# Two places for the turned contexts, and new orders of the same work on five engines

## The diff under test

`ctxT` becomes two tiles by the pair's parity, and both its writers wait for the gate and state products of one pair further back. The tile `mean_part` is dropped: that product is written into `y_rest`, and the difference goes in place; `ones_rows` shares the tile of `earlier_raw`. The orders of GpSimd, ScalarE, VectorE and TensorE within a turn are changed. During setup, one addition takes its 1.0 from a column in place of a constant.

```diff
-        xT, ctxT, h1T = ([sb(f"{n}{part}", [P, C, 2, SEQ], f32r) for part in "hl"] 
-                                for n in ("xT", "ctxT", "h1T"))
+        xT, h1T = ([sb(f"{n}{part}", [P, C, 2, SEQ], f32r) for part in "hl"] 
+                                for n in ("xT", "h1T"))
+
+        ctxT = [[sb(f"ctxT{part}{p}", [P, C, 2, SEQ], f32r) for part in "hl"] for p in range(2)]
...
-        mean_scaled, mean_part, y_rest = sb("mean_scaled", [P, 2]), sb("mean_part", [P, 2, D]), sb("y_rest", [P, 2, D])
-        ones_rows, sign_row = sb("ones_rows", [P, P]), sb("sign_row", [P, D])
+        mean_scaled, y_rest = sb("mean_scaled", [P, 2]), sb("y_rest", [P, 2, D])
+        ones_rows, sign_row = earlier_raw, sb("sign_row", [P, D])
...
 # GpSimd
             def turn(t, par):
+                if exists(t - 2):
+                    await_event(pool, dve_ve1, 1, t - 2, 1)
+                    await_event(pool, dve_in, 1, t - 3, 1)
+                    await_event(pool, dve_gate, 1, t - 3, 1)
+                    scale(t - 2, ve1, rs1, rs1_done)
                 copy_ids(t + 2, par)
...
                 if exists(t - 2):
-                    await_event(pool, dve_ve1, 1, t - 2, 1)
-                    await_event(pool, dve_in, 1, t - 3, 1)
-                    await_event(pool, dve_gate, 1, t - 3, 1)
-                    scale(t - 2, ve1, rs1, rs1_done)
-                if exists(t - 2):
...
-                gather(t + 2, par)
                 if exists(t - 3):
                     await_event(pool, dve_ve2, 1, t - 3, 1)
...
                     nc.gpsimd.tensor_tensor(state_low[:], state_in[:], state_high[:].bitcast(fp32),
                                             ALU.subtract).then_inc(state_lows, 1)
+                gather(t + 2, par)
                 if exists(t - 3):
                     await_event(pool, dve_scaled, 1, t - 3, 1)
-                    nc.gpsimd.tensor_tensor(mean_part[:], sign_row[:].unsqueeze(1).to_broadcast([P, 2, D]),
+                    nc.gpsimd.tensor_tensor(y_rest[:], sign_row[:].unsqueeze(1).to_broadcast([P, 2, D]),
...
-                    nc.gpsimd.tensor_tensor(y_rest[:], h1[:], mean_part[:], ALU.subtract).then_inc(pool_rest, 1)
+                    nc.gpsimd.tensor_tensor(y_rest[:], h1[:], y_rest[:], ALU.subtract).then_inc(pool_rest, 1)
...
 # ScalarE
-                        await_event(act, pe_o, 1, pair - 1, 1)
-                        await_event(act, pe_gate, 1, pair - 1, 1)
-                        await_event(act, pe_state, 1, pair - 1, 1)
-                        nc.scalar.copy(ctxT[0][:], ctx_feat[:]).then_inc(act_ctxT, 1)
+                        await_event(act, pe_o, 1, pair - 2, 1)
+                        await_event(act, pe_gate, 1, pair - 2, 1)
+                        await_event(act, pe_state, 1, pair - 2, 1)
+                        nc.scalar.copy(ctxT[1 - par][0][:], ctx_feat[:]).then_inc(act_ctxT, 1)
...
                 exponentials(2)
+                move_probsT(3)
                 if exists(t + 1):
...
-                move_probsT(3)
                 exponentials(3)
...
+                move_ctx(t - 1)
                 move_probsT(5)
-                move_ctx(t - 1)
+                move_block(t - 3, h1T[0], g3, pe_h1T, pe_ffn, act_h1T)
                 exponentials(5)
-                move_block(t - 3, h1T[0], g3, pe_h1T, pe_ffn, act_h1T)
                 move_probsT(6)
...
 # VectorE
                     norm_stats(t - 2, h0[par], dve_h0, stats1, dve_st1)
+                if exists(t - 2):
+                    await_stats(t - 2, dve_st1, rs1_done)
 
                 maxima(0)
                 if exists(t - 2):
-                    await_stats(t - 2, dve_st1, rs1_done)
+                    norm_moments(stats1, mv1, ve1, dve_mv1, dve_ve1, t - 2)
...
-                if exists(t - 2):
-                    norm_moments(stats1, mv1, ve1, dve_mv1, dve_ve1, t - 2)
-                invert_sums()
+                if exists(t):
+                    await_event(dve, pe_v, 1, t, 1)
+                    await_event(dve, pe_pv, 1, t - 2, 1)
+                    nc.vector.tensor_tensor(
+                        v_wide[par][:, :, :, HD:VROW].rearrange("p b a (i w) -> p (b a) i w", w=VW)[:, :, :, 0:HD],
...
                 maxima(1)
                 low_features(t + 1, xT, g3, act_x, pe_v, dve_xlo)
+                invert_sums()
...
-                if exists(t):
-                    await_event(dve, pe_v, 1, t, 1)
-                    await_event(dve, pe_pv, 1, t - 2, 1)
-                    nc.vector.tensor_tensor(
-                        v_wide[par][:, :, :, HD:VROW].rearrange("p b a (i w) -> p (b a) i w", w=VW)[:, :, :, 0:HD],
...
-                maxima(3)
                 if exists(t - 3):
                     await_stats(t - 3, dve_st2, dve_scaled)
...
                     norm_moments(stats2, mv2, ve2, dve_mv2, dve_ve2, t - 3)
+
+                maxima(3)
...
                 normalise_context()
+                sums(4)
 
                 maxima(5)
-                sums(4)
+                if exists(t - 1):
+                    await_event(dve, act_ctxT, 1, t - 1, 1)
+                    await_event(dve, pe_gate, 1, t - 3, 1)
+                    await_event(dve, pe_state, 1, t - 3, 1)
+                    nc.vector.tensor_tensor(ctxT[1 - par][1][:], ctx_feat[:], ctxT[1 - par][0][:].bitcast(fp32),
+                                            ALU.subtract).then_inc(dve_ctxlo, 1)
                 if exists(t + 1):
                     split_low(q_low, g0, bq_col, q_high, act_qhi, dve_qlo)
-                if exists(t - 1):
-                    await_event(dve, act_ctxT, 1, t - 1, 1)
-                    await_event(dve, pe_gate, 1, t - 2, 1)
-                    await_event(dve, pe_state, 1, t - 2, 1)
-                    nc.vector.tensor_tensor(ctxT[1][:], ctx_feat[:], ctxT[0][:].bitcast(fp32),
-                                            ALU.subtract).then_inc(dve_ctxlo, 1)
+                low_features(t - 3, h1T, g3, act_h1T, pe_ffn, dve_h1lo)
+
+                maxima(6)
+                if exists(t - 3):
+                    await_event(dve, rs2_done, 1, t - 3, 1)
+                    await_event(dve, pool_rest, 1, t - 4, 1)
+                    nc.vector.tensor_tensor(mean_scaled[:], mv2[:, :, 0], rs2[:], ALU.mult).then_inc(dve_scaled, 1)
                 if exists(t - 2):
                     await_event(dve, pe_gate, 1, t - 2, 1)
...
-                if exists(t - 3):
-                    await_event(dve, rs2_done, 1, t - 3, 1)
-                    await_event(dve, pool_rest, 1, t - 4, 1)
-                    nc.vector.tensor_tensor(mean_scaled[:], mv2[:, :, 0], rs2[:], ALU.mult).then_inc(dve_scaled, 1)
-
-                maxima(6)
-                low_features(t - 3, h1T, g3, act_h1T, pe_ffn, dve_h1lo)
                 sums(5)
...
 # TensorE
                 context(t - 1, 1 - par)
+
+                attention(4)
                 if exists(t - 1):
                     await_first((dve_v, 1, t, 1), (dve_h0, 1, t - 2, 1))
                     invert_rows(g2)
-
-                attention(4)
                 if exists(t + 1):
...
                 attention(5)
-                if exists(t - 2):
-                    await_first((dve_y, 1, t - 4, 1), (dve_gate, 1, t - 3, 1))
-                    token_major(g1, wg, ctxT, PARTS, pe_gate)
-
-                attention(6)
                 if exists(t - 3):
                     await_event(pe, pool_h1, 1, t - 3, 1)
                     await_first((dve_klo, C, t + 1, C), (dve_h1lo, 1, t - 4, 1))
                     to_features(g3, lambda b: h1[:, b], pe_h1T)
+                if exists(t - 2):
+                    await_first((dve_y, 1, t - 4, 1), (dve_gate, 1, t - 3, 1))
+                    token_major(g1, wg, ctxT[par], PARTS, pe_gate)
+
+                attention(6)
                 if exists(t - 1):
                     await_event(pe, dve_ctxlo, 1, t - 1, 1)
-                    token_major(g2, wo, ctxT, PARTS, pe_o)
+                    token_major(g2, wo, ctxT[1 - par], PARTS, pe_o)
```

More of the change, by code:

```diff
@@ L88, in build @@
         gb_row = sb("gb_row", [P, D])
-        zero_col, eps_col = sb("zero_col", [P, 1]), sb("eps_col", [P, 2])
+        zero_col, unit_col, eps_col = sb("zero_col", [P, 1]), sb("unit_col", [P, C]), sb("eps_col", [P, 2])
         bv_rows, bo_row = sb("bv_rows", [P, 2, D]), sb("bo_row", [P, D])
@@ L136, in build @@
         gated = sb("gated", [P, 2, D])
-        wo_cent, bo_cent, wo_turned, bo_turned, ws_raw = mean_part, gated[:, 0], gate_in, gate_tanh, state_mid
+        wo_cent, bo_cent, wo_turned, bo_turned, ws_raw = y_rest, gated[:, 0], gate_in, gate_tanh, state_mid
         y = [sb(f"y{p}", [P, 2, D]) for p in range(2)]
@@ L288, in _ @@
             nc.gpsimd.memset(ones_col[:], 1.0).then_inc(const_step, 1)
+            pool.wait_ge(earlier_made, 3)
             nc.gpsimd.memset(ones_rows[:], 1.0).then_inc(ones_made, 1)
@@ L502, in _ @@
             nc.vector.memset(eps_col[:], EPS).then_inc(eps_made, 1)
```

(25 more changed lines are left out.)

## The computation

```python
x = emb[inp]                                   # 64 x 128 x 256
q, k, v = x @ Wq.T + bq, x @ Wk.T + bk, x @ Wv.T + bv   # 16 heads of 16
attn = softmax(q @ k.T / sqrt(16))
h = (attn @ v) @ Wo.T + bo
u = layernorm(h)
a = sigmoid(log_decay)
Bu = (u @ B_w.T) @ C_w.T
s = exclusive_scan(a, Bu)                      # s[t] = a * s[t-1] + Bu[t-1]
h = h + sigmoid(u @ gate_w.T + gate_b) * s
h = h + layernorm(h) @ sign(weight).T
```

## Baseline

| what | before |
| --- | --- |
| median of 3 runs | 690.28 us (690.0 to 690.36) |
| the profiled execution: time, span | 690.76 us, 688.7 us |
| PE busy | 628.8 us (91% of the span) |
| DVE busy | 616.4 us (89%) |
| ACT busy | 592.2 us (86%) |
| POOL busy | 428.4 us (62%) |
| granted TensorE clock | 0.988 of full speed |

### Its profile

One profiled execution on the slowest core, in us unless ns is written; L12 is line 12 of the kernel. 1 busy time (PEld: TensorE's weight loads), 2 busy tenths in 40 slices (PEclk: granted clock), 3 DMA queues, 4 the chain that ended last, 5 costly groups with the idle time before them and its releaser, 6 DMA issues. The chain is left out here.

```text
span 688.7 us, 21152 instructions
## 1 busy us (share of the span) xinstructions
PE 628.8 (91%) x6633; PEld 593.6 (86%) x6633; DVE 616.4 (89%) x1343; ACT 592.2 (86%) x2219; POOL 428.4 (62%) x464
## 2 busy tenths in 40 slices
PE   3678999999999999999999999999999999999772
PEld 2567989999999999999999999999999999999662
DVE  5666899999999999999999999999999999999893
ACT  3199999999999999999999999999999999999810
POOL 7401567666667676666676676666676776665595
PEclk9899999999999999999999999999999999999997
DMA  5323322233333322233443322333344322333000
GB/s 154 115 93 108 109 80 91 93 109 109 124 122 122 122 78 91 92 104 122 122 122 122 105 84 91 100 107 122 122 122 122 84 89 90 103 122 109 17 32 31
DMA packets 56162, 69.81 MB, mean 101 GB/s; under 512 B 6785, under 2 KB 41793, under 8 KB 56129
## 3 DMA queue, kind: packets, MB, share of 16 engines
q1 hardware_dynamic: 52048, 60.48, 26.8%
q0 software_dynamic: 3072, 8.39, 5.5%
q10 hardware_dynamic: 1008, 0.53, 0.3%
HBM read 10.65 MB, written 8.39 MB: 28 GB/s over the span
## 5 line engine op out<-in xcount | busy, mean ns | idle before, releaser
L420 ACT ACTIVATE probs<-ps_s,neg_max 128x128 f32<-128x128 f32 x1024 | 343.6, 400 | 11.4 <-DVE neg_max L583 11.4
L583 DVE TENSOR_REDUCE neg_max<-ps_s 128x4 f32<-128x512 f32 x256 | 175.6, 686 | 33.0 <-PE ps_s L750 28.9
L430 ACT COPY probsT<-ps_t 128x512 f32<-128x512 f32 x256 | 162.4, 634 | 15.9 <-PE ps_t L850 15.9
L850 PE MATMUL ps_t<-ident,probs 128*128 128x128 f32 x1024 | 156.1, 275 | 11.7 <-ACT probsT L430 10.1
L420 ACT ACTIVATION_READ_ACCUMULATOR probs<-ps_s,neg_max 128x1 f32 x640 | 157.3, 246 | 0.0
L850 PEld LDWEIGHTS ps_t<-ident,probs 128*128 128x128 f32 x1024 | 114.0, 141 | 20.5 <-issue 8.9
L750 PE MATMUL ps_s<-k_stack,q_stack 128*128 128x256 f32 x512 | 123.9, 323 | 0.0
L323 POOL TENSOR_TENSOR h<-gated,h 128x512 f32<-128x512 f32 x32 | 41.0, 1283 | 82.5 <-DVE gated L659 47.4
L360 POOL TENSOR_TENSOR mean_part<-sign_row,mean_scaled 128x512 f32<-128x512 f32 x32 | 33.3, 1041 | 93.9 <-DVE mean_scaled L736 93.8
L750 PEld LDWEIGHTS ps_s<-k_stack,q_stack 128*128 128x128 f32 x512 | 77.4, 191 | 0.1
L309 POOL DMA_INDIRECT x_emb<-in_emb,id_col x64 | 66.2, 1035 | 15.6 <-issue 14.3
(11 more groups left out here) (148 smaller groups left out, 1929.8 us busy)
## 6 DMA issues: line engine op xcount, KB each, us to landing
k_stack<-k_high SPq DMA_DIRECT2D x128, 128.0 KB, 3.5
q_stack<-q_high SPq DMA_DIRECT2D x64, 256.0 KB, 2.5
k_stack<-k_low SPq DMA_DIRECT2D x64, 128.0 KB, 3.4
q_stack<-q_low SPq DMA_DIRECT2D x32, 256.0 KB, 2.4
out<-y SPq DMA_DIRECT2D x32, 256.0 KB
x_emb<-in_emb,id_col POOLq DMA_INDIRECT x64, 3.9
raw<-in_wkT SPq DMA_DIRECT2D x1, 256.0 KB, 3.5
raw<-in_wqT SPq DMA_DIRECT2D x1, 256.0 KB, 4.2
```

Of the source, the lines that this page charges most:

```text
L420: last = nc.scalar.activation(probs[s % 2][:, j], ps_s[s % 2][:, j * SEQ:j * SEQ + SEQ], ACT.Exp, bias=neg_max[s % 2][:, j:j + 1], accum_o ...
L430: nc.scalar.copy(probsT[st][vp if st < AHEAD else 0][:], ps_t[:]).then_inc(act_pT, 1)
L583: nc.vector.tensor_reduce(neg_max[s % 2][:], ps_s[s % 2][:].rearrange("p (h k) -> p h k", h=HPS), axis=AX.X, op=ALU.max, negate=True).then ...
L850: last = nc.tensor.transpose(ps_t[:, j * SEQ:j * SEQ + SEQ], probs[st % 2][:, j], ident[:])
```

## Measured

Change in run time: -3.1%.

The kernel after takes 668.1 us (667.48 to 670.66), the kernel before beside it 690.32 us: a ratio of 0.9691, 95% interval 0.9667 to 0.9715.

A forecast was written before the change was run, and what follows sets the result against it. TensorE was taken to bound the steady turns, matmuls filling 97.83 of 100 us. Saving 0.42 us over some 31 turns, 13 us, less 1 to 2 us for a new small wait, gave 678.5 us, 8 times in 10 between 669 and 690.

The forecast's parts named there:

- TensorE's wait for the turned context at the output product: Output product for the context's low part: 17.0 us over 26 turns at the weight load, removed by second place and reordering.
- the price of the wait: At the output product: 0.65 us a turn at the weight load, of which 0.42 us, idle matmul time, counted as saved.
- the whole term: Steady turns: 0.42 us saved over some 31 turns, 13 us in all.
- TensorE's own work: Steady turns: matmuls' 97.83% of a 19.2 us turn, 18.8 us a turn, can't be saved.
- The small wait that was taken off: Step six's transposes need a block ScalarE moves behind q's high part and the context; 1 to 2 us off the gain.
- The strongest way to a slower kernel: That block, with q's low part later, holds TensorE 0.7 us a turn: about 699 us; slower by over 0.2%, chance 0.17.
- VectorE had to fill its gap first: VectorE waits 13.6 us for scores, 0.5 us a turn; the values' addition, ahead of the second maximum, fills that.

## Looking back

### Why the prediction missed by half

**The main cause of the gain is that TensorE's wait for the turned context at the output product is gone, and it was the forecast one.** The steady turn went from 19.49 to 18.82 us, 0.66 us less, and from pair 0 to pair 31 that made 19.8 of the 22.0 us that the profiled spans differ by. It takes two things together: the second place, and the new orders of the second half of the turn (the context's copy ahead of the block of probabilities of step five, its subtraction ahead of q's low part, the turned `h` ahead of the gate product). With the place alone the turn was 19.38 us (686.8 us), with all new orders on a single place 20.57 us (720.0 us), and with the place and the second half's orders 19.00 us (674.0 us). Which of these moves are needed was not taken apart.

These kernels all have the column of ones of the setup addition, and its tile has a price of its own: in the kernel before, the addition with that column made the turn 19.61 us, and an unused tile of the column's size in its place 19.60 us, as TensorE's products for k and q became slower. Beside 19.61 us the place alone is worth 0.23 us a turn, just what the wait at the output product's load lost (0.70 to 0.47 us), the place with the second half's orders 0.61 us, and the whole change 0.79 us. The prediction had no term for this price.

**The step that failed is the price of the wait.** The prediction saw 0.65 us a turn at the weight load and 0.42 us of idle matmul time, and took the smaller as the whole term, 13 us. From load to load, the turned `h` (the four matmuls that transpose `h`, which stood just ahead of the output product), with the wait behind it, went from 1.12 to 0.43 us: the wait cost 0.69 us. At the 0.65 us of the load the term would have been 20 us. Why the matmuls show less can be seen in the trace before:

```profile
375.14 0.46 PEld L827 LDWEIGHTS ps_g<-ident,h 128*128 128x128 f32 x4
375.24 0.60 PE L827 MATMUL ps_g<-ident,h 128*128 128x128 f32 x4
...
376.25 0.19 PEld L750 LDWEIGHTS ps_g<-woh,ctxTh 128*128 128x128 f32 x1 [0.65 <-DVE ctxTl L723]
376.25 0.38 PE L750 MATMUL ps_g<-woh,ctxTh 128*128 128x256 f32 x1 [0.41 <-DVE ctxTl L723]
```

The four transposes are drawn to 375.60 us as loads and to 375.84 us as matmuls, and what follows starts at 376.25 us in both rows, so the drawn matmuls cover the first 0.24 us of the stop. Two other kernels show the same difference: with the place alone the load waited 12.2 us over 26 turns, 0.47 us each, where matmuls showed 6.0 us, 0.23 us each; with the orders on a single place the gate product and the wait behind it took 3.07 us in place of 1.42 us, 1.65 us more, where matmuls showed 35.4 us over 25 turns, 1.42 us each.

The prediction also held that TensorE's own work, its matmul share of 97.83% of a turn of 19.2 us or 18.8 us, can't be saved. That has the same fault, and a second one: 26 waits in 500 us gave the 19.2 us, where the turn from load to load is 19.49 us. The same share of 19.49 us is 19.1 us, and the kernel after is below it. That its turn of 18.82 us agrees with the stated 18.8 us is luck.

The Trainium skill says in "Perfetto Trace Analysis", section "Identifying the Most-Contended Engine", that the matmuls' busy share is not a good measure of how near a kernel is to its bound, and names the share of the weight loads, beside the share of peak arithmetic, to be used instead. This trace agrees: matmuls went from 97.83 to 100.00 of 100 us, loads from 93.25 to 97.05, while the turn became 3.4% shorter.

**The setup addition was left out of the sum.** It is worth some 2 us: in the kernel before, the addition with its column declared behind all other tiles made the time 688.05 in place of 690.39 us (0.9969, 0.995 to 0.9989); undone in the kernel after, it moved the ratio from 0.9691 to 0.9724, 2.3 us, with intervals that overlap. In the trace before it lasted 5.87 us for two numbers a partition, and a look at the setup would have shown that; in the kernel after it lasts 0.15 us. With the constant it ended just as GpSimd's fills of the stacks did. The Trainium skill has such a hold in "Advanced Engine Details and Errata", section "Mode Summary": VectorE's second port is shared with GpSimd, and VectorE's two-port instructions and GpSimd's block each other. The trace agrees as far as it shows: the operations of one tile with a constant that met the fills (5.87 and 6.00 us for the addition, 4.32 us for another one in the kernel after) ended within 0.3 us of them, and the addition of two tiles did not wait. The fills show no hold: 3.53 and 1.82 us with the constant and without.

**The small wait that was taken off, 1 to 2 us, did not come.** The prediction expected TensorE's transposes of step six, which follow the gate product, to wait for a block that ScalarE now moves behind q's high part and the context. From the gate product's first load to theirs it took 1.42 us, no more than the 1.50 us before. The strongest way to a slower kernel in the prediction, that TensorE is held by that block, became real only with a single place, where this stretch took 3.07 us.

**That VectorE had to fill its gap first was right for a small part only.** The prediction held that VectorE must follow, by the values' addition moved ahead of the second maximum into its 0.5 us of waiting for scores. With the place and the second half's orders, and that addition where it was before, TensorE's wait for the context was gone already, though VectorE still waited 8.2 us for scores in 500 us. The first half's orders, of which the addition is one, take the turn from 19.00 to 18.82 us then; without the second half's orders they bring nothing: 19.38 us with them and without. In the kernel after the engine that is full is VectorE: busy 97.86 of 100 us, with 2.9 us of waits for other engines in 500 us, while ScalarE waits 11.0 us for its maxima. And making TensorE's k and q products 0.03 to 0.04 us shorter each there left the turn at 18.83 us. That VectorE now sets the turn is argued from these; no run made its work shorter.

### What to carry to other kernels

In these traces a stop of TensorE is priced at the weight load, or from load to load across the stop, not by the gap that the drawn matmuls leave; and a turn's length is measured from one instruction to the same one a turn later. A second buffer and the orders around it are one change: here the buffer alone gave a third of the gain or less, because VectorE was at other work when the freed copy was ready, and the orders on a single buffer lost 4%, because the copy that was moved ahead still waited for the gate product and held what stood behind it. And a setup row of several us for a few numbers may be a hold by another engine, to be looked up before the steady turns alone are added up. Last, a part kernel is compared with a kernel before that has the same tiles, since here a tile of 8 bytes a partition took 0.1 us a turn.

### What the runs showed of the hardware that was not expected

An unused tile of 8 bytes a partition, declared ahead of others, made the kernel before 3.0 us slower (1.004, 1.002 to 1.006): k's and q's products, which stream `xT`, went from 1.39 to 1.44 us, twelve matmuls each. They took 1.43 to 1.45 us in every kernel with a tile in that place, and 1.39 to 1.40 us in all those without one or with the column declared last. That it is the address at which `xT` then starts is argued, not shown; no run placed `xT` by itself. In the kernel after, the column's tile has no cost in the turn: it was 18.82 us with the column in that place and 18.83 us with the column declared last.

An addition of two numbers a partition on VectorE with a constant (a TENSOR_SCALAR) took 6.00 us beside two GpSimd fills of 3.53 and 1.82 us, until both were done, and 0.15 us with a tile in the constant's place. Two operations of two tiles and a constant (SCALAR_TENSOR_TENSOR) beside an earlier fill took 0.76 us together, without a hold.
